# A decoder layer on one core: q and k projected straight into transposed form, rope's halves swapped by transfers, LayerNorm's last step on VectorE

**Profiler page.** How to read it: one execution, slowest core, us unless ns; L and a number is a source line. 1 busy time by engine, 2 the same in 40 slices (tenths; PEclk the granted TensorE clock), 3 DMA queues, 4 the chain that set the end, 5 groups by cost and what they waited for, 6 DMA issues and landing times.

```text
span 1100.1 us, 44352 instructions
## 1 busy us (share of the span) xinstructions
PE 1044.3 (95%) x18624; PEld 872.3 (79%) x18624; DVE 882.4 (80%) x1414; ACT 712.9 (65%) x1158; POOL 925.9 (84%) x1159
## 2 busy tenths in 40 slices
PE   4899999999999999999999999999999999999964
PEld 3788788888888888888888888888888888888753
DVE  6788888888888888888888888888888888888642
ACT  2466676666666667667666666666766766666641
POOL 4678988988988888898898898888889889889742
PEclk9999999999999999999999999999999999999995
DMA  3000000000000000000000000000000000000000
GB/s 121 6 14 22 12 21 20 10 19 19 16 13 19 18 10 19 19 10 19 19 11 18 19 17 12 19 19 10 19 19 10 19 19 12 17 19 15 10 14 8
DMA packets 39780, 20.11 MB, mean 18 GB/s; under 512 B 5312, under 2 KB 39232, under 8 KB 39744
## 3 DMA queue, kind: packets, MB, share of 16 engines
q1 hardware_dynamic: 39744, 19.58, 6.2%
HBM read 15.37 MB, written 4.19 MB: 18 GB/s over the span
## 4 chain that ended last, share of the span: by engine, by line
PE 70%; POOL 17%; issue 6%; DVE 4%; ACT 1%; DMA 1%; POOLq 0%; SPq 0%; ACTq 0%; DVEq 0%
PE slot L360 15%; POOL cprobs L713 7%; PE slot L344 6%; PE slot L301 6%; PE slot L329 6%; PE bank L336 5%; PE slot L320 5%; PE slot L302 5%; PE slot L303 5%; PE slot L353 5%; POOL rstd L666 4%; POOL x1n L671 3%; PE bank L452 2%; PE bank L376 2%; POOL x2n L671 2%
## 5 line engine op out<-in xcount | busy, mean ns | idle before, releaser
L301 PE MATMUL slot<-w_hi,xnT_hi 128*128 128x512 f32 x384 | 170.8, 445 | 9.3 <-DVE xnT_lo L589 5.5
L302 PE MATMUL slot<-w_lo,xnT_hi 128*128 128x512 f32 x384 | 153.1, 399 | 0.0
L303 PE MATMUL slot<-w_hi,xnT_lo 128*128 128x512 f32 x384 | 152.9, 398 | 0.0
L713 POOL TENSOR_TENSOR cprobs<-cexps,cinv 128x1024 f32<-128x1024 f32 x64 | 122.0, 1906 | 19.8 <-DVE cinv L601 19.8
L572 DVE TENSOR_REDUCE cmax<-slot 128x16 f32<-128x1024 f32 x64 | 78.4, 1224 | 70.2 <-PE slot L344 70.2
L336 PE MATMUL bank<-wo,oT 128*128 128x128 f32 x1024 | 125.0, 275 | 2.8 <-ACT oT L498 2.8
L336 PEld LDWEIGHTS bank<-wo,oT 128*128 128x128 f32 x1024 | 119.3, 192 | 8.8 <-issue 3.3
L518 ACT ACTIVATE ck_j<-bank,cbk_j,jmask 128x128 f32<-128x128 f32 x256 | 96.5, 458 | 41.4 <-PE bank L416 41.4
L683 POOL TENSOR_TENSOR probs<-exps,pinv 128x1024 f32<-128x1024 f32 x64 | 122.0, 1906 | 0.0
L666 POOL TENSOR_TENSOR rstd<-veps,neg_half 128x1 f32<-128x1 f32 x192 | 108.0, 562 | 15.0
L557 DVE TENSOR_TENSOR k_sin<-slot,rope_s 128x1024 f32<-128x1024 f32 x64 | 78.4, 1224 | 38.5 <-PE slot L303 38.5
(11 more groups left out here) (83 smaller groups left out, 2843.3 us busy)
## 6 DMA issues: line engine op xcount, KB each, us to landing
x_in<-in_x SPq DMA_DIRECT2D x64, 64.0 KB, 1.8
ctxT<-in_ctx_t SPq DMA_DIRECT2D x64, 64.0 KB, 1.9
x_res<-in_x SPq DMA_DIRECT2D x64, 64.0 KB, 1.7
out_y<-y SPq DMA_DIRECT2D x64, 64.0 KB, 1.6
w_qkv<-in_w_k SPq DMA_DIRECT2D x1, 512.0 KB, 3.9
w_qkv<-in_w_q SPq DMA_DIRECT2D x1, 512.0 KB, 4.7
w_qkv<-in_w_v SPq DMA_DIRECT2D x1, 512.0 KB, 5.6
wo<-in_w_o SPq DMA_DIRECT2D x1, 512.0 KB, 3.5
```

The costliest lines, as they stand in the source:

```text
L301: mm(cols, xnT_hi[:], hi, start=True, stop=False)
L302: mm(cols, xnT_hi[:], lo, start=False, stop=False)
L303: last = mm(cols, xnT_lo[:], hi, start=False, stop=True)
L713: tt(cprobs[:], cexps[:], for_heads(cinv, SEQ), ALU.mult).then_inc(g_cprobs, 1)
```

**Timings so far.**

| | value |
|---|---|
| time, median of 3 runs | 1102.18 us (1101.32 to 1102.56) |
| profiled execution, its time and its span | 1102.29 us, span 1100.1 us |
| granted TensorE clock, mean | 0.984 of full speed |
| busy TensorE (matmuls) | 1044.3 us, 95% |
| busy GpSimd | 925.9 us, 84% |
| busy VectorE | 882.4 us, 80% |
| busy ScalarE | 712.9 us, 65% |
| chain of waits that ended last | TensorE 70%, GpSimd 17%, issue 6%, VectorE 4% |
| DMA engines, mean over the span | 6.2% of 16 engines, 18 GB/s |
| matmuls of lines 301, 302, 303 (fp32r, 512 columns), mean each | 445, 399, 398 ns |
| w_k, w_q, w_v (512 KB each), issue to landing | 3.9, 4.7, 5.6 us |

**Task.**

```python
x = x + self_attention(layernorm(x), W_qkv, W_out)              # 128 -> 3 * 1024, rope on q and k, 1024 -> 128
x = x + cross_attention(layernorm(x), ctx, ctx, Wq, ..., Wo)    # 128 -> 128
x = x + clip(layernorm(x) @ (sign(weights)).T * scale + bias, -100, 100)

def rotary_embedding(x, seq_len, head_dim):
    out1 = x1 * cos - x2 * sin     # x1 = even elements, x2 = odd ones
    out2 = x1 * sin + x2 * cos

scores = q @ k.T / sqrt(64); causal mask; softmax; @ v
```

**Change tried.**

- q and k are projected transposed: the weight block of 128 columns (one pair of heads) is the stationary side and the transposed normalised x the moving one, eight plain fp32 matmuls of 128 by 128 for each of q and k. v keeps its three fp32r matmuls per half.
- The 16 transposes of q and k and ScalarE's two copies of them go. ScalarE makes one more copy of the transposed x, in plain fp32.
- Rope's halves now lie on partitions. VectorE still makes two products each for q and k; four transfers within SBUF (32 partitions by 4 KB each) swap the halves of the sine product, and GpSimd adds it to the cosine product in one operation of 128x1024 instead of two of 128x512. The tables are transposed in the setup.
- The last step of the three LayerNorms, (x - mean) * rstd, goes from GpSimd to VectorE.
- The pipeline has stages 0 to 8, the order of the pieces on each engine is new, and so is who shares which PSUM slot.
- High and low parts of the weights are made in the setup for v alone.

```diff
-        w_qkv = [sb(f"w_qkv{i}", [P, F]) for i in range(3)]
-        w_hi = [sb(f"w_hi{i}", [P, F], F32R) for i in range(3)]
-        w_lo = [sb(f"w_lo{i}", [P, F], F32R) for i in range(3)]
+        w_qk = [sb(f"w_qk{i}", [P, F]) for i in range(2)]
+        w_v = sb("w_v", [P, F])
+        wv_hi = sb("wv_hi", [P, F], F32R)
+        wv_lo = sb("wv_lo", [P, F], F32R)
...
-        rope_c = sb("rope_c", [P, HD])
-        rope_s = sb("rope_s", [P, HD])
+
+        rope_raw = sb("rope_raw", [SEQ, 2, 2, HD])
+        rope_c = sb("rope_c", [P, SEQ])
+        rope_s = sb("rope_s", [P, SEQ])
...
-        xnT_hi = sb("xnT_hi", [P, P], F32R)
-        xnT_lo = sb("xnT_lo", [P, P], F32R)
+        xnT = [sb(f"xnT{i}", [P, P]) for i in range(2)]
+        xnT_hi = [sb(f"xnT_hi{i}", [P, P], F32R) for i in range(2)]
+        xnT_lo = [sb(f"xnT_lo{i}", [P, P], F32R) for i in range(2)]
+
         q_cos = sb("q_cos", [P, F])
         q_sin = sb("q_sin", [P, F])
+        q_swap = sb("q_swap", [P, F])
+        qT = sb("qT", [P, F])
         k_cos = sb("k_cos", [P, F])
         k_sin = sb("k_sin", [P, F])
-        q_rot = sb("q_rot", [P, F])
-        k_rot = sb("k_rot", [P, F])
-        qT = sb("qT", [P, PAIRS, P])
-        kT = sb("kT", [P, PAIRS, P])
+        k_swap = sb("k_swap", [P, F])
+        kT = sb("kT", [P, F])
         v = [sb(f"v{i}", [P, F]) for i in range(2)]
...
-        C_SCORES, K_T, Q, C_ATTEND = range(4)
-        in_slot0 = [(4, d_csub), (1, a_kT), (0, d_q), (4, a_coT)]
-        c_scores_psum = k_t_psum = q_psum = c_attend_psum = slot[0]
-        V, Q_T, SCORES = range(3)
-        in_slot1 = [(1, a_v), (1, a_qT), (1, d_sub)]
-        v_psum = q_t_psum = scores_psum = slot[1]
-        PROBS_T, ATTEND, K, C_PROBS_T = range(4)
-        in_slot2 = [(3, a_pT), (3, a_oT), (0, d_k), (4, a_cpT)]
-        probs_t_psum = attend_psum = k_psum = c_probs_t_psum = slot[2]
-        C_OUT, OUT, C_K, X2_T, C_Q = range(5)
-        in_bank0 = [(5, d_x2), (3, d_x1), (3, a_ck), (5, a_x2T), (3, a_cq)]
-        c_out_psum = out_psum = c_k_psum = x2_psum = c_q_psum = bank[0]
-        C_V, X_T, X1_T, FFN = range(4)
-        in_bank1 = [(4, a_cv), (0, d_xlo), (3, a_x1T), (5, d_ffn)]
-        c_v_psum = x_psum = x1_psum = ffn_psum = bank[1]
+        C_ATTEND, PROBS_T, ATTEND, C_PROBS_T = range(4)
+        in_slot0 = [(7, a_coT), (4, a_pT), (4, a_oT), (6, a_cpT)]
+        c_attend_psum = probs_t_psum = attend_psum = c_probs_t_psum = slot[0]
+        SCORES, V, Q = range(3)
+        in_slot1 = [(3, d_sub), (2, a_v), (1, d_q)]
+        scores_psum = v_psum = q_psum = slot[1]
+        C_SCORES, K = range(2)
+        in_slot2 = [(5, d_csub), (1, d_k)]
+        c_scores_psum = k_psum = slot[2]
+        C_OUT, X_T, C_K, C_V = range(4)
+        in_bank0 = [(7, d_x2), (1, d_xlo), (4, a_ck), (5, a_cv)]
+        c_out_psum = x_psum = c_k_psum = c_v_psum = bank[0]
+        X1_T, C_Q, X2_T, FFN, OUT = range(5)
+        in_bank1 = [(5, a_x1T), (5, a_cq), (8, a_x2T), (8, d_ffn), (4, d_x1)]
+        x1_psum = c_q_psum = x2_psum = ffn_psum = out_psum = bank[1]
...
+            def swap(to, of, done):
+
+                for at in range(0, P, HD):
+                    first, second = slice(at, at + HD // 2), slice(at + HD // 2, at + HD)
+                    sp.dma_start(to[first, :], of[second, :]).then_inc(done, 16)
+                    sp.dma_start(to[second, :], of[first, :]).then_inc(done, 16)
...
+                if t2.exists():
+                    if not t2.looped:
+                        sp.wait_ge(d_ksin, t2.n + 1)
+                    sp.sem_inc(s_to_k)
+                    swap(k_swap, k_sin, k_swapped)
...
+                if t1.exists():
+                    sp.wait_ge(d_qsin, t1.n + 1)
+                    if not t1.looped:
+                        if t1.exists(1):
+                            sp.wait_ge(g_q, t1.n)
+                    sp.sem_inc(s_to_q)
+                    swap(q_swap, q_sin, q_swapped)
...
-            def projection(psum, which):
-                for cols, hi, lo in zip(halves(psum), halves(w_hi[which]), halves(w_lo[which])):
-                    mm(cols, xnT_hi[:], hi, start=True, stop=False)
-                    mm(cols, xnT_hi[:], lo, start=False, stop=False)
-                    last = mm(cols, xnT_lo[:], hi, start=False, stop=True)
+            def projection_t(psum, w, xT):
+
+                for pair, cols in enumerate(squares(psum)):
+                    last = mm(cols, w[:, pair * P:(pair + 1) * P], xT[:], start=True, stop=True)
+                return last
+
+            def projection(psum, t):
+                hi_x, lo_x = xnT_hi[t.par], xnT_lo[t.par]
+                for cols, hi, lo in zip(halves(psum), halves(wv_hi), halves(wv_lo)):
+                    mm(cols, hi_x[:], hi, start=True, stop=False)
+                    mm(cols, hi_x[:], lo, start=False, stop=False)
+                    last = mm(cols, lo_x[:], hi, start=False, stop=True)
                 return last
...
-                if t1.exists():
-                    pe.wait_ge(*read_out(in_slot0, K_T, s))
-                    pe.wait_ge(g_k, t1.n + 1)
-                    transposes(k_t_psum, k_rot[:]).then_inc(t_kT, 1)
-                if t0.exists():
-                    if not t0.looped:
-                        pe.wait_ge(*read_out(in_slot2, K, s))
-                    pe.wait_ge(d_xlo, t0.n + 1)
-                    if not t0.exists(1):
-                        pe.wait_ge(dve_setup, 1)
-                    projection(k_psum, 1).then_inc(t_k, 1)
...
-                if t1.exists():
-                    pe.wait_ge(*read_out(in_slot1, Q_T, s))
-                    pe.wait_ge(g_q, t1.n + 1)
-                    transposes(q_t_psum, q_rot[:]).then_inc(t_qT, 1)
-                if t0.exists():
-                    pe.wait_ge(*read_out(in_slot0, Q, s))
-                    if not t0.exists(1):
-                        pe.wait_ge(dve_setup, 2)
-                    projection(q_psum, 0).then_inc(t_q, 1)
...
+                if t1.exists():
+                    if not t1.looped:
+                        pe.wait_ge(*read_out(in_slot1, Q, s))
+                    pe.wait_ge(a_xT, t1.n + 1)
+                    if not t1.exists(1):
+                        pe.wait_ge(w_in[0], 16)
+                    projection_t(q_psum, w_qk[0], xnT[t1.par]).then_inc(t_q, 1)
...
+                if t1.exists():
+                    if not t1.looped:
+                        pe.wait_ge(*read_out(in_slot2, K, s))
+                    if not t1.exists(1):
+                        pe.wait_ge(w_in[1], 16)
+                    projection_t(k_psum, w_qk[1], xnT[t1.par]).then_inc(t_k, 1)
...
-                if t1.exists():
-                    act.wait_ge(t_kT, t1.n + 1)
-                    copy(wide(kT), k_t_psum[:]).then_inc(a_kT, 1)
...
-                if t1.exists():
-                    act.wait_ge(t_qT, t1.n + 1)
-                    copy(wide(qT), q_t_psum[:]).then_inc(a_qT, 1)
...
+                if t1.exists():
+                    act.wait_ge(t_xT, t1.n + 1)
+                    copy(xnT[t1.par][:], x_psum[:, 0:P])
+                    copy(xnT_hi[t1.par][:], x_psum[:, 0:P]).then_inc(a_xT, 1)
...
+                if t2.exists():
+                    if not t2.looped:
+                        if t2.exists(1):
+                            dve.wait_ge(g_k, t2.n)
+                    if not t2.exists(1):
+                        dve.wait_ge(rope_ready, 1)
+                    times(k_cos, k_psum, rope_c).then_inc(d_k, 1)
+                if t3.exists():
+                    dve.wait_ge(t_s, t3.n + 1)
+                    reduce(pmax[:], by_head(scores_psum[:], SEQ), AX_X, ALU.max).then_inc(d_max, 1)
...
+                if t1.exists():
+                    if not t1.looped:
+                        dve.wait_ge(g_rstd[0], t1.n + 1)
+                    ts(xn[:], x_in[t1.par][:], mv[0][:, 0:1], rstd[0][:], ALU.subtract, ALU.mult).then_inc(d_xn[0], 1)
...
+                if t7.exists():
+                    dve.wait_ge(g_rstd[2], t7.n + 1)
+                    ts(x2n[:], x2[t7.par][:], mv[2][:, 0:1], rstd[2][:], ALU.subtract, ALU.mult).then_inc(d_xn[2], 1)
...
+                    dve.wait_ge(t_q, t1.n + 1)
+                    if not t1.looped:
+                        if t1.exists(1):
+                            dve.wait_ge(q_swapped, SWAPS * t1.n)
+                    if not t1.exists(1):
+                        dve.wait_ge(rope_ready, 1)
+                    times(q_sin, q_psum, rope_s).then_inc(d_qsin, 1)
+                if t4.exists():
+                    dve.wait_ge(g_rstd[1], t4.n + 1)
+                    ts(x1n[:], x1[t4.par][:], mv[1][:, 0:1], rstd[1][:], ALU.subtract, ALU.mult).then_inc(d_xn[1], 1)
+                if t1.exists():
+                    if not t1.looped:
+                        if t1.exists(1):
+                            dve.wait_ge(g_q, t1.n)
+                    if not t1.exists(1):
+                        dve.wait_ge(rope_ready, 1)
```

(206 more changed lines are left out.)

362 lines of the change are left out of this document (133 added, 229 removed).

**Estimate beforehand.** The prediction took VectorE as the limit at 14.1 us a step, 14.6 us with idle time: 64 x 14.6 = 934 us, plus 70 us filling and draining and a few us for two stages, about 1008 us (965 to 1060, 8 in 10).

**Effect.** The edit cost 7.1% of the run time.

The changed kernel takes 1179.99 us (median of 4 runs, 1178.18 to 1180.31) against 1101.99 us before (median of 4). The ratio is 1.0705, 95% interval 1.0686 to 1.0723: it is 7% slower.

A forecast was written before the change was run, and what follows sets the result against it.

The forecast's parts named there:

- the price of a norm on VectorE: Three 128x128 norms moved to VectorE, priced by an add starting 0.20 us before its successor: 0.6 us more a step.
- VectorE's other work: VectorE's ten wide operations, which it keeps after the change: 13.5 us a step.
- VectorE would become the limit of the changed kernel: VectorE at 14.1 us a step would set the pace, above TensorE's 12.9 us.
- The feared ring: Swaps' round trip or the shared slot's engine cycle exceeds 16.1 us a step, say 17, giving 1165 us; slower: 0.06.
- TensorE's gain: TensorE falls about 3.1 us to 12.9 us a step, through cheaper q and k projections and 16 transposes dropped.
- the 14.6 us a step of the prediction: Forecast step of the changed kernel: VectorE's 14.1 us plus some idle time from the ring through the shared slot.
- one step of 16.1 us: Step of the kernel before, one tile, read from 499.20 to 515.29 us; 64 of them make 1030 us.
- filling and draining: Pipeline start and end outside the 64 steps: 70 us, plus a few us for two more stages.
- the transfers' own landing time stays hidden: Swaps move 1 MB a step over DMA engines 6% busy and should stay hidden behind the additional stages.

**Why the prediction was wrong.**

The prediction was 1008 us (965 to 1060), the measured time 1180 us, 7% slower than before.

**The main cause: a LayerNorm step on VectorE stands still while a GpSimd instruction runs.** In the changed kernel the three norms of 128x128, xn, x2n and x1n, took 2.06, 1.95 and 0.70 us (medians), and each ended 0.07 to 0.10 us behind the end of a GpSimd instruction of 1.9 to 2.4 us that had started before it. With the norms' instruction replaced, in the same place and with the same waits, by a reduction that copies its input (0.28 us in the middle of such a GpSimd instruction), the kernel took 992 us, 10% less than the one before. So the hold-up costs 188 us of the 1180, and turns a gain of 10% into a loss of 7%. Where GpSimd was idle the same norm took 0.34 us, in three other runs that moved norms or transfers. The Trainium skill, page "SBUF — State Buffer", section "Who interferes with whom", has the rule: VectorE and GpSimd share a pair of SBUF ports, `tensor_scalar` can enter a mode that takes it, and "whoever issues first gets the shared pair for the whole instruction"; `tensor_reduce` on trn2 "never contends". The runs agree on both, 2.06 us for the norm against 0.28 us for the reduction in xn's place; which ports an instruction held no trace shows.

**The step that failed: the price of a norm on VectorE.** The prediction put it at 0.20 us, because an add of the same size starts 0.20 us before the instruction behind it, and had no term for a wait on GpSimd. That add is another operation (`tensor_tensor`), reads one side from PSUM and stayed at 0.29 us under kT's add on GpSimd; the norm (`tensor_scalar`) reads and writes SBUF alone and was held up. No run separates the operation from the memory. By starts of successive instructions the norms took 2.06 (605.14 to 607.20), 1.87 and 0.63 us, together 4.56 us in place of the 0.6 us forecast. With the 13.5 us of VectorE's other work that makes 18.1 us, half a us over the step of 17.6 us. Most of it is a matter of counting. Busy time includes the last 0.09 us of an instruction that nothing follows at once (k's sine product is busy 1.23 us but its successor starts after 1.14 us), and VectorE had five such gaps a step before and none in the changed kernel. That VectorE would become the limit of the changed kernel was right (busy 800.00 of 800 us), but not for the reason given: without the hold-up its 14.0 us a step lie under TensorE's 14.5 us.

**The feared ring.** The prediction's way to a slower kernel was a cycle through transfers or all engines, 17 us a step, 1165 us (64 x 17 + 74, its own terms, is 1162). That the time came out near it is luck, as the cycle was not the cause: with the transfers and the order left in and the norms alone made short the loss is gone (992 us). The transfers do take part, as an amplifier. The x load waits for xn, k's transfers stand behind that load on SyncE, and that puts kT's add on GpSimd over x2n. With k's transfers issued first, x2n fell from 1.95 to 0.34 us and the kernel to 1084 us, 1.8% faster than before (1.5 to 2.0%).

**TensorE's gain was over-sized.** The forecast was 3.1 us a step less, to 12.9 us. In the run with the norms replaced, TensorE was busy all the time at 14.5 us a step (14.43 and 14.61 us in turn). The mean durations of the fp32r matmuls, 0.40 to 0.45 us, were taken as their price. In the trace before, the six of one projection start at 600.22 us and the next instruction at 601.71 us, so they cost 1.49 us and not the 2.48 us that their means add up to:

```profile
600.22 0.48 PE L301 MATMUL slot<-w_hi,xnT_hi 128*128 128x512 f32 x1
...
601.71 0.27 PE L429 MATMUL bank<-ident,x2n 128*128 128x128 f32 x1
...
613.10 1.04 PE L360 MATMUL slot<-ident,k_rot 128*128 128x128 f32 x8
613.89 0.48 PE L301 MATMUL slot<-w_hi,xnT_hi 128*128 128x512 f32 x1
```

The same count in the run with the norms replaced gives 1.79 us (602.41 to 604.20) for the eight plain fp32 matmuls:

```profile
602.41 1.95 PE L333 MATMUL slot<-xnT,w_qk 128*128 128x128 f32 x16
604.20 0.39 PE L490 MATMUL bank<-ctxT,cwk 128*128 128x128 f32 x2
```

So the plain projection is 0.3 us dearer, twice a step, and only the transposes of q and k are a gain, 0.79 us each (613.10 to 613.89 us for k in the kernel before): 1.6 - 0.6 = 1.0 us. TensorE's time a step fell by 1.6 us, from 16.1 (792.37 of 800 us, at 16.25 us a step) to 14.5 us. The other 0.6 us lie in operations that both kernels have and that follow each other more closely in the new order: by starts, the eight transposes of probs went from 1.02 to 0.87 us, those of cprobs from 0.97 to 0.87 us, the one of x2n from 0.39 to 0.20 us, and several small ones by 0.1 us or less. This error was hidden in the measured kernel, whose TensorE was idle 14% of the time. That the 14.6 us a step of the prediction nearly equal the 14.5 us of the run with the norms replaced is luck: they were VectorE's 14.1 us plus idle time, and it was TensorE that set the pace there.

**A smaller misreading.** The prediction took one step of 16.1 us for all. The steps before alternate between 16.09 and 16.40 us, so filling and draining took 1100 - 64 x 16.25 = 60 us and not 70, and each engine's busy time a step is 1% more than it said.

**What was right:** VectorE's other work (13.5 us, and 0.6 us for three unhindered operations: 672.42 us in 48 steps is 14.0 us in the run with the norms replaced), and that the transfers' own landing time stays hidden: GpSimd's wait of 2.55 us in front of kT was still there at 992 us. Filling and draining did not grow with the two added stages: 1178 - 64 x 17.6 = 52 us.

**What undoing the norms' move showed:** putting them back on GpSimd gave 1238 us, and moving two of them on VectorE to where GpSimd was idle gave 1251 us, though those two fell to 0.34 us. In the first, TensorE waited 2.4 us a step for x1n in front of the scores and GpSimd 4.1 us for k's transfers; in the second, a later xn delayed the x load and k's transfers, GpSimd waited 5.4 us for them, and x1n then fell under probs (1.92 us). Neither number prices the hold-up.

**What to carry to other kernels.**

Before an operation goes from GpSimd to VectorE, ask what GpSimd runs at that moment, and price the operation by what is left of that GpSimd instruction, not by a different operation of the same size. It depends on the operation: here a `tensor_scalar` from SBUF to SBUF was held up, a `tensor_reduce` from SBUF to SBUF was not, nor was an add that reads PSUM. Where instructions overlap, take a price from the spacing of starts in the timeline and not from the mean duration, and take the step from two successive tiles where the kernel handles tiles in pairs. To price one suspected cost in a kernel whose engines are chained by order, replace the instruction in its place; moving it changes the rings as well.

**What the runs showed of the hardware.**

- A `tensor_scalar` of 128x128 fp32 from SBUF to SBUF on VectorE took 0.34 us beside an idle GpSimd and up to 2.1 us when it started during a GpSimd `tensor_tensor` of 1.9 to 2.4 us, ending 0.07 to 0.10 us after it. One that started in the last 0.15 us of such an instruction took 0.33 us. A `tensor_reduce` of the same size in the same place took 0.28 us.
- A transfer within SBUF of 32 partitions by 4 KB took SyncE about 0.58 us to issue (0.51 to 0.61 us in one step), so four of them occupied its queue for 2.4 us (607.91 to 610.33), about as long as one takes to land (2.3 us).
- A wait of TensorE can cost twice. With the norms on GpSimd it waited 2.1 to 2.7 us in each step for x1n. The stretches below are ahead of one such wait, the wait, two behind it, and one after (the granted clock is the third number from the end):

```profile
611.40:613.40 2.00, 2.00 (x20) 1.95 (x18) 1.80 (x3) 1.70 (x4) 1.92 (x5) 1.00 0.10 23
613.50:615.60 2.10, 0.04 (x1) 0.00 (x0) 2.10 (x3) 0.00 (x0) 2.10 (x3) 1.00 0.95 213
615.70:617.20 1.50, 1.50 (x69) 1.21 (x73) 0.12 (x1) 0.36 (x2) 1.42 (x5) 0.56 0.16 47
617.40:619.40 2.00, 2.00 (x69) 1.86 (x62) 0.00 (x0) 0.23 (x2) 2.00 (x2) 0.52 0.12 33
621.00:623.00 2.00, 2.00 (x80) 1.44 (x80) 1.97 (x5) 0.86 (x2) 1.89 (x3) 1.00 0.00 0
```

  The granted clock is 1.00 through the wait, then 0.56 and 0.52 (about the lower of its two levels, 1.2 GHz), then 1.00 again. At 0.52 the 64 score matmuls took 1.92 us, against 1.10 us in the kernel before, and VectorE waited for them. It did not happen behind every wait: of 36 groups of 64 score matmuls from 200 to 900 us, 18 took 1.10 us and 18 took 1.65 to 1.93 us, and behind the next wait, of 2.4 us, the clock stayed at 1.00. In the changed kernel, where TensorE was idle 14% of the time in waits of 1.5 us at most, it was 1.00 throughout from 200 to 1000 us.
